# Routed experts with a scatter-add per pair: four accumulators in DRAM and two chains in place of two accumulators and one chain

## The chip, the cores and the metric

The kernel runs on one core of a Trainium2 chip. The metric is the device time of one execution in microseconds (us), from start to end, on that core. The engines are TensorE (PE in the profile, PEld its weight loads), VectorE (DVE), ScalarE (ACT), GpSimd (POOL) and SyncE (SP), which runs a queue of DMA issues only.

## What is computed

One layer on 2048 tokens (2 sequences of 1024) of width 256, all in float32: a layer norm, then a linear attention block and a mixture of experts on the normalised rows, both added to the input. Cut to what matters here:

```python
xn = layernorm(x)                                        # 2048 x 256
# attention: one vector A per sequence, no softmax
Q, K, V = split(xn @ W_in.T + b_in);  Q, K = rope(Q), rope(K)
A = sum over tokens of (K / |K|) * V
att = (A * Q) @ W_out.T + b_out + xn
# experts: 64 of them, 6 per token, at most 64 tokens each
scores = softmax(xn @ gate_w.T);  topk_w, topk_idx = top_k(scores, 6)
buf_tok, buf_w = for each expert its first 64 tokens and their scores (empty slots: token T, weight 0)
gx  = xn[buf_tok]                                        # gather: 64 experts x 64 rows
gu  = gx @ gate_up_proj[e];  g, u = split(gu);  hid = silu(g) * u
eo  = (hid @ down_proj[e]) * buf_w
routed = zeros(T + 1, 256).at[buf_tok].add(eo)[:T]       # scatter-add
shared = (silu(xn @ shared_gate.T) * (xn @ shared_up.T)) @ shared_down.T
out = x + att + routed + shared
```

## The kernel before

The tokens are 16 tiles of 128 rows. A first stage (about 70 us) normalises them, writes the normalised rows and then their 64 scores into a DRAM table `token_rows` (SP, lines 382 to 399), computes logits, top-6 and the slot lists of the experts, and starts the QKV products. After the row writes and the score writes SP issues the weights of the first three pairs and then zeros for the sums (lines 400 to 407).

The main loop takes the 64 experts as 32 pairs; the two experts of a pair lie in partitions 0 to 63 and 64 to 127. Each engine has its own program of the loop, with this path for pair i:

- GpSimd, line 525: an indirect DMA gathers 128 rows of `token_rows` into `gx[i % 4]`, six pairs ahead; it waits until pair i-4's rows have been transposed.
- TensorE: two transposes of the rows (line 825), the up products of both experts (line 896), a transpose of `hid` (line 911), the down products (line 941). ScalarE copies and applies silu, VectorE makes `hid` (line 1144).
- VectorE, line 1151 in `output(i)`: copies the 128 x 256 result into `eo[i % 4]`, once the scatter of pair i-4 is done.
- GpSimd, line 557: an indirect DMA adds the 128 rows of `eo[i % 4]` into `expert_sums` in DRAM, at the rows in `to_row[:, i]`.
- SP (lines 369 to 377, 408): loads weights three pairs ahead.

Other work is laid into the loop by hand, in a list `FILL` per pair: QKV projections (pairs 1 to 5; `inverse_norms` on GpSimd and `accumulate` on VectorE belong to them), the shared expert (pairs 6 to 24), Q transposes and the output projection (pairs 24 to 31). All engines keep program order.

A token can be chosen by both experts of a pair, so the two halves of a scatter go to two different accumulators of 2048 + 64 rows in `expert_sums`: `base` (lines 443 to 445) sets the row offset of each half. Scatters of different pairs can hit the same row of one accumulator, so they follow one another strictly:

```python
549                    pool.wait_ge(scattered, 16 * i)
...
556                        pool.wait_ge(scattered, 16 * NP)
```

The last pair is split in two scatters (lines 552 to 556), both into the second accumulator, so that the first one is complete one step earlier. At the end SP reads the first accumulator into `q` in eight parts of 256 KB (line 417) as soon as the first 31 scatters are done and the last Q tile is transposed; VectorE adds the parts to `x` (line 1241). After the last scatter SP reads the second accumulator into a ring of six places in `w_raw` (line 423), VectorE adds it (line 1246), and ScalarE's queue writes each part of the output (line 709).

Of the kernel before, what the change touches and what calls it, by code (L numbers as in the profile page):

```python
# [35 lines left out]
P = 128  # L36
# [17 lines left out]
SUMROWS = T + CAP  # L54
# [13 lines left out]
RING = 6  # L68
# [18 lines left out]


# [21 lines left out]
def build(nc, X, W_in, b_in, W_out, b_out, gate_w, gate_up, down, sh_gate, sh_up, sh_down,  # L110
# [32 lines left out]
    with ExitStack() as ctx:  # L143
# [40 lines left out]
        base = sb("base", [P, 1])  # L184
        base_last = sb("base_last", [P, 1])
        to_last = sb("to_last", [CAP, 1], U32)
# [12 lines left out]
        padc = sb("padc", [P, NP])  # L199
        from_row = sb("from_row", [P, NP], U32)  # L200
# [34 lines left out]
        xn = q  # L235
        bias = gx[:, :, :].rearrange("p r c -> p (r c)")[:, 0:QKV + D]
# [81 lines left out]
        scattered = sem("scattered")  # L318
        sum_in = [sem(f"sum_in{g}") for g in range(NT // PART)]
        sum1_in = [sem(f"sum1_in{g}") for g in range(NT // PART)]  # L320
# [38 lines left out]
        def _(sp):  # L359
# [37 lines left out]
            for n in range(NG):  # L397
                sp.wait_ge(scores_ok, n + 1)
                sp.dma_start(rows_d[:, TG * n:TG * n + TG, D:ROW], scores[:, TG * n:TG * n + TG, :]).then_inc(scores_out, 16)
# [3 lines left out]

            sp.wait_ge(vconst_ok, 1)
            for n in range(3):
                sp.dma_start(sums_p[:, share * n:share * n + share, :],
                             zeros[:, None, :].to_broadcast([P, share, D])).then_inc(zero_out, 16)
            for i in range(NW, NP):
                weights(i)

            sums_d = sums.rearrange("(s r) d -> s r d", s=2)
            sp.wait_ge(scattered, 16 * (NP - 1))
            sp.wait_ge(qt_ok, NT)
            for n in range(NT // PART):
                if n >= 6:
                    sp.wait_ge(half_sum, n - 3)
                sp.dma_start(q[:, PART * n:PART * n + PART, :],
                             sums_d[0, PART * P * n:PART * P * (n + 1), :].rearrange("(n p) d -> p n d", p=P)).then_inc(sum_in[n], 16)
            sp.wait_ge(scattered, 16 * (NP + 1))
            for n in range(NT // PART):  # L420
                if n >= RING:
                    sp.wait_ge(total_ok, n - RING + 1)
                sp.dma_start(w_raw[:, PART * (n % RING):PART * (n % RING) + PART, :],
                             sums_d[1, PART * P * n:PART * P * (n + 1), :].rearrange("(n p) d -> p n d", p=P)).then_inc(sum1_in[n], 16)
# [4 lines left out]
        def _(pool):  # L429
# [13 lines left out]
            done(pool.memset(base[0:P // 2, :], float(T)))  # L443
            done(pool.memset(base[P // 2:P, :], float(T + SUMROWS)))
            done(pool.memset(base_last[:, :], float(T + SUMROWS)))
# [95 lines left out]
            for i in range(NP):  # L541
# [6 lines left out]
                if i:  # L548
                    pool.wait_ge(scattered, 16 * i)

                parts = [(slice(0, P), to_row[:, i:i + 1])]
                if i == NP - 1:
                    parts = [(slice(0, CAP), to_row[0:CAP, i:i + 1]), (slice(CAP, P), to_last[:, :])]
                for at, index in parts:
                    if at.start:
                        pool.wait_ge(scattered, 16 * NP)
                    pool.indirect_dma_start(sums[:, :], bass.IndirectOffsetOnAxis(ap=index, axis=0),  # L557
                                            eo[at, i % 4, :], None, bounds_check=2 * SUMROWS - 1, oob_is_err=True,
                                            compute_op=ALU.add).then_inc(scattered, 16)
            pool.wait_ge(scattered, 16 * (NP + 1))  # L560


        @block.scalar
# [723 lines left out]
```

## Time and profile before

| | |
|---|---|
| time, median of 3 runs | 276.92 us (275.31 to 276.93) |
| span of the profiled execution, first to last instruction | 272.7 us |
| what lies around the span, by the three runs | 2.6 to 4.2 us |
| busy: PE, PEld, DVE, ACT, POOL | 191.6, 139.5, 160.4, 89.4, 137.8 us |
| DMA packets, bytes, mean rate | 43132, 46.66 MB, 171 GB/s |
| mean granted clock of TensorE | 0.861 of 2.4 GHz |

The profiled execution has no time of its own beside its span; the three runs stand for it. In the views times are microseconds from the start of the span, those marked ns aside. A row of the time view gives start, duration, engine, line of the kernel, operation, output and inputs, the number of instructions merged, and in brackets how long the engine was idle before and what ended that. L557 is line 557; SPq is a DMA issue on SP. A row of the windows view gives the window, its length, the busy time (and instructions) of PE, PEld, DVE, ACT and POOL, then TensorE's mean granted clock as a share of 2.4 GHz, the mean busy share of the 16 DMA engines, and what they moved in GB/s. The chain is followed back from the last instruction to what released each step; "issue" in it is time in which the engine waited for nothing that the profile shows.

### The profile page before, as it was taken

The page shows a single profiled execution, that of the slowest core. Times are in us where ns is not written, and L with a number is a line of the kernel's source. Part 1 is how long each engine was busy: PE and PEld are TensorE (multiplying, and loading weights), DVE is VectorE, ACT ScalarE, POOL GpSimd, SP SyncE. Part 2 cuts the span into 40 slices and gives each one's busy share as a digit, 9 for nine tenths or more (in the row PEclk, how much of TensorE's full clock was granted, in tenths as well). Part 3 has the DMA queues.
Part 4 walks back from the last instruction along what each step waited for, and adds up shares of the span by engine and source line. Part 5 has one row for each costly group of instructions (what it writes and reads, how often), then busy time and mean ns, then how long its engine had stood idle before and what let it go on. Part 6 is the DMA issues. An engine that isn't in the chain of part 4 may idle for free.

```text
span 272.7 us, 4023 instructions
## 1 busy us (share of the span) xinstructions
PE 191.6 (70%) x1153; PEld 139.5 (51%) x1153; DVE 160.4 (59%) x485; ACT 89.4 (33%) x293; POOL 137.8 (51%) x144
## 2 busy tenths in 40 slices
PE   7596668989698999779997788677697989000000
PEld 7384457968566776346664644544465857000000
DVE  7859986999737775457969163163364455101652
ACT  1579324695433344115233133124123322000000
POOL 2465635998867576455543563465464333332200
PEclk9959768999989999979999799799799899655555
DMA  6897000499627868677878567568667543227588
GB/s 203 280 312 227 21 19 21 101 285 378 221 88 179 202 171 195 165 163 210 231 164 228 128 175 201 145 159 207 154 138 213 111 111 35 23 30 189 160 288 314
DMA packets 43132, 46.66 MB, mean 171 GB/s; under 512 B 5412, under 2 KB 42086, under 8 KB 43112
## 3 DMA queue, kind: packets, MB, share of 16 engines
q1 hardware_dynamic: 34776, 34.88, 41.9%
q0 software_dynamic: 6160, 9.44, 19.5%
q10 hardware_dynamic: 2176, 2.10, 2.2%
q8 instruction: 9, 0.15, 0.2%
q14 instruction: 11, 0.09, 0.1%
HBM read 33.17 MB, written 13.24 MB: 170 GB/s over the span
## 4 chain that ended last, share of the span: by engine, by line
DMA 51%; PE 15%; issue 13%; POOL 9%; ACT 5%; DVE 4%; POOLq 1%; SPq 0%; DVEq 0%
DMA expert_sums<-eo,to_row 41%; DMA gx<-token_rows,from_row 3%; DMA w_raw<-expert_sums 3%; PE ps L737 3%; PE ps L798 2%; PE ps L806 2%; POOL kv L355 2%; PE ps L896 2%; DMA x<-in_L_attn_X_dram 1%; DMA expert_sums<-eo,to_last 1%; PE ps L883 1%; POOL k L344 1%; POOL rot_k L342 1%; POOL rot_k L341 1%; DVE stats L962 1%
## 5 line engine op out<-in xcount | busy, mean ns | idle before, releaser
L557 POOL DMA_INDIRECT expert_sums<-eo,to_row x32 | 51.7, 1617 | 72.8 <-DMA expert_sums<-eo,to_row 45.1
L525 POOL DMA_INDIRECT gx<-token_rows,from_row x32 | 34.3, 1072 | 9.7 <-issue 9.1
L653 ACT ACTIVATE gxT<-ps 128x256 f32<-128x256 f32 x32 | 12.4, 388 | 73.3 <-PE ps L911 71.7
L896 PE MATMUL ps<-gu,gxT 128*64 128x192 f32 x256 | 30.9, 367 | 0.0
L825 PE MATMUL ps<-ident,gx 128*128 128x128 f32 x64 | 16.7, 345 | 19.5 <-DMA gx<-token_rows,from_row 18.9
L825 PEld LDWEIGHTS ps<-ident,gx 128*128 128x128 f32 x64 | 10.1, 207 | 32.1 <-DMA gx<-token_rows,from_row 21.6
L1151 DVE COPY eo<-ps 128x256 f32<-128x256 f32 x32 | 13.5, 422 | 19.4 <-PE ps L941 11.9
L737 PE MATMUL ps<-wT_hi,xT_hi 128*128 128x512 f32 (+1 forms) x64 | 22.6, 354 | 0.0
L737 PE MATMUL ps<-wT_lo,xT_hi 128*128 128x512 f32 (+1 forms) x64 | 22.5, 352 | 0.0
L737 PE MATMUL ps<-wT_hi,xT_lo 128*128 128x512 f32 (+1 forms) x64 | 22.5, 352 | 0.0
L941 PE MATMUL ps<-dn,hidT 96*64 96x256 f32 x128 | 20.9, 405 | 0.0
L896 PEld LDWEIGHTS ps<-gu,gxT 128*64 128x64 f32 x256 | 16.7, 146 | 7.5 <-issue 4.9
L1144 DVE SCALAR_TENSOR_TENSOR hid<-sg,wsl,ps 128x96 f32<-128x96 f32 x32 | 10.0, 313 | 17.2 <-ACT sg L660 16.6
L1241 DVE TENSOR_TENSOR x<-x,q 128x512 f32<-128x512 f32 x8 | 5.5, 692 | 18.9 <-DMA q<-expert_sums 18.7
L1157 DVE TENSOR_TENSOR qT_lo<-ps,qT_hi 128x256 fp32r<-128x256 f32 x16 | 6.8, 424 | 13.9 <-ACT qT_hi L666 13.8
L737 PE MATMUL ps<-bias_hl,ones 128*128 128x512 f32 (+1 forms) x32 | 13.0, 405 | 2.1 <-ACT v L574 2.1
L570 ACT ACTIVATE q<-ps 128x256 f32<-128x256 f32 x16 | 6.1, 383 | 23.1 <-PE ps L737 23.1
L737 PEld LDWEIGHTS ps<-wT_hi,xT_hi 128*128 128x128 f32 x64 | 12.8, 200 | 1.5
L737 PEld LDWEIGHTS ps<-wT_lo,xT_hi 128*128 128x128 f32 x64 | 12.7, 198 | 1.6
L737 PEld LDWEIGHTS ps<-wT_hi,xT_lo 128*128 128x128 f32 x64 | 12.7, 198 | 1.6
L911 PE MATMUL ps<-ident,hid 128*96 128x128 f32 x32 | 9.4, 293 | 5.7 <-DVE hid L1144 5.7
L1123 DVE SCALAR_TENSOR_TENSOR acc<-kv,rnorm,acc 128x256 f32<-128x256 f32 x14 | 6.7, 482 | 10.5 <-issue 9.9
(167 smaller groups left out, 498.5 us busy)
## 6 DMA issues: line engine op xcount, KB each, us to landing
gu<-_L_ffn_gate_up_proj_dram SPq DMA_DIRECT2D x64, 192.0 KB
dn<-in_L_ffn_down_proj_dram SPq DMA_DIRECT2D x32, 192.0 KB, 3.4
expert_sums<-zeros SPq DMA_DIRECT2D x3, 1408.0 KB, 11.9
x<-in_L_attn_X_dram SPq DMA_DIRECT2D x4, 512.0 KB, 5.5
token_rows<-q SPq DMA_DIRECT2D x4, 512.0 KB, 4.6
q<-expert_sums SPq DMA_DIRECT2D x8, 256.0 KB, 4.0
w_raw<-expert_sums SPq DMA_DIRECT2D x8, 256.0 KB, 5.1
out_dram<-x ACTq DMA_DIRECT2D x8, 256.0 KB, 4.9
```

Source lines behind the costliest of these rows:

```text
L525: pool.indirect_dma_start(gx[:, i % 4, :], None, rows[:, :], bass.IndirectOffsetOnAxis(ap=from_row[:, i:i + 1], axis=0), bounds_check=T - ...
L557: pool.indirect_dma_start(sums[:, :], bass.IndirectOffsetOnAxis(ap=index, axis=0), eo[at, i % 4, :], None, bounds_check=2 * SUMROWS - 1, o ...
L653: act.activation(gxT[:, i % 2, :, :], ps[:, B_GXT, 0:D].rearrange("p (k c) -> p k c", k=KD), ACT.Copy).then_inc(gxT_ok, 1)
L737: mm = pe.matmul(o, a, b, start=(m == 0), stop=(m == len(mms) - 1))
L825: tr = pe.transpose(ps[:, B_GXT, 0:D][:, P * kd:P * kd + P], gx[:, i % 4, kd:D:KD], ident[:, :])
L896: mm = pe.matmul(ps[CAP * e:CAP * e + CAP, B_H, 0:2 * I], gxT[:, i % 2, kd, CAP * e:CAP * e + CAP], gu[:, i % NW, e, kd, :], start=(kd == ...
L911: pe.transpose(ps[0:I, B_GXT, D:D + P], hid[:, :], ident[:, :]).then_inc(ht_ok, 1)
L941: mm = pe.matmul(ps[CAP * e:CAP * e + CAP, B_EO[i % 2], 0:D], hidT[:, CAP * e:CAP * e + CAP], dn[:, i % NW, e, :], start=True, stop=True)
L1123: dve.scalar_tensor_tensor(out=acc[:, s, :], in0=kv[:, t % POOL_T, :], scalar=rnorm[:, t:t + 1], in1=acc[:, s, :], op0=ALU.mult, op1=ALU.a ...
L1144: dve.scalar_tensor_tensor(out=hid[:, :], in0=sg[:, :], scalar=wsl[:, i % 4:i % 4 + 1], in1=ps[:, B_H, I:2 * I], op0=ALU.mult, op1=ALU.mul ...
L1151: dve.tensor_copy(eo[:, i % 4, :], ps[:, B_EO[i % 2], 0:D]).then_inc(eo_ok, 1)
L1157: dve.tensor_tensor(qT_lo[:, t % 2, :, :], ps[:, B_QT[t % 2], 0:D].rearrange("p (k c) -> p k c", k=KD), qT_hi[:, t % 2, :, :].bitcast(F32) ...
```

## The change

`expert_sums` gets four accumulators instead of two: two chains with two halves each. Pair i goes to chain `i % 2`, the last three (29, 30, 31) all to chain 1, so chain 0 has 15 scatters and ends with pair 28, chain 1 has 17. Each chain has its own semaphore `sent[c]`, and a scatter waits only for the one before it on its chain. The last pair is no longer split. The sums are twice as many rows, so twice as many zeros are written; SP issues these, behind the first three weights, ahead of the score writes instead of behind them. At the end SP reads accumulators 0 and 1 (chain 0) into `q` and into the space of `xT_hi`, part by part in turn, and after chain 1 is done accumulators 2 and 3 into `q` and the space of `xT_lo`. VectorE adds all four; the first two parts of the first two accumulators are added before `output(31)`. The setup of `base` and the computation of `to_row` follow from it. The core of the diff:

```diff
-SUMROWS = T + CAP
+ACCROWS = T + CAP
+SUMROWS = 2 * ACCROWS
...
+LAST_ALONE = 3
...
+CHAIN = [i % 2 if i < NP - LAST_ALONE else 1 for i in range(NP)]
+SENT = [CHAIN[:i + 1].count(CHAIN[i]) for i in range(NP)]
...
-            for n in range(NG):
-                sp.wait_ge(scores_ok, n + 1)
-                sp.dma_start(rows_d[:, TG * n:TG * n + TG, D:ROW], scores[:, TG * n:TG * n + TG, :]).then_inc(scores_out, 16)
             weights(0)
             weights(1)
             weights(2)
             sp.wait_ge(vconst_ok, 1)
             for n in range(3):
                 sp.dma_start(sums_p[:, share * n:share * n + share, :],
                              zeros[:, None, :].to_broadcast([P, share, D])).then_inc(zero_out, 16)
+            for n in range(NG):
+                sp.wait_ge(scores_ok, n + 1)
+                sp.dma_start(rows_d[:, TG * n:TG * n + TG, D:ROW], scores[:, TG * n:TG * n + TG, :]).then_inc(scores_out, 16)
             for i in range(NW, NP):
                 weights(i)
-            sums_d = sums.rearrange("(s r) d -> s r d", s=2)
-            sp.wait_ge(scattered, 16 * (NP - 1))
+            sums_d = sums.rearrange("(a r) d -> a r d", a=4)
+            def read_back(a, n, into):
+                sp.dma_start(into[:, PART * n:PART * n + PART, :],
+                             sums_d[a, PART * P * n:PART * P * (n + 1), :].rearrange("(n p) d -> p n d", p=P)).then_inc(sum_in[a][n], 16)
+            sp.wait_ge(sent[0], 16 * CHAIN.count(0))
             sp.wait_ge(qt_ok, NT)
+            sp.wait_ge(shup_ok, 3 * NG)
             for n in range(NT // PART):
-                if n >= 6:
-                    sp.wait_ge(half_sum, n - 3)
-                sp.dma_start(q[:, PART * n:PART * n + PART, :],
-                             sums_d[0, PART * P * n:PART * P * (n + 1), :].rearrange("(n p) d -> p n d", p=P)).then_inc(sum_in[n], 16)
-            sp.wait_ge(scattered, 16 * (NP + 1))
+                read_back(0, n, q)
+                read_back(1, n, x_hi_f)
+            sp.wait_ge(sent[1], 16 * CHAIN.count(1))
             for n in range(NT // PART):
-                if n >= RING:
-                    sp.wait_ge(total_ok, n - RING + 1)
-                sp.dma_start(w_raw[:, PART * (n % RING):PART * (n % RING) + PART, :],
-                             sums_d[1, PART * P * n:PART * P * (n + 1), :].rearrange("(n p) d -> p n d", p=P)).then_inc(sum1_in[n], 16)
+                sp.wait_ge(half_sum, n + 1)
+                read_back(2, n, q)
+                read_back(3, n, x_lo_f)
...
-            done(pool.memset(base[0:P // 2, :], float(T)))
-            done(pool.memset(base[P // 2:P, :], float(T + SUMROWS)))
-            done(pool.memset(base_last[:, :], float(T + SUMROWS)))
+            for half in range(2):
+                rows_of = slice(CAP * half, CAP * half + CAP)
+                done(pool.memset(base[rows_of, :], float(T + ACCROWS * (2 + half))))
+                done(pool.memset(base[rows_of, 0:NP - LAST_ALONE:2], float(T + ACCROWS * half)))
...
-                if i:
-                    pool.wait_ge(scattered, 16 * i)
-                parts = [(slice(0, P), to_row[:, i:i + 1])]
-                if i == NP - 1:
-                    parts = [(slice(0, CAP), to_row[0:CAP, i:i + 1]), (slice(CAP, P), to_last[:, :])]
-                for at, index in parts:
-                    if at.start:
-                        pool.wait_ge(scattered, 16 * NP)
-                    pool.indirect_dma_start(sums[:, :], bass.IndirectOffsetOnAxis(ap=index, axis=0),
-                                            eo[at, i % 4, :], None, bounds_check=2 * SUMROWS - 1, oob_is_err=True,
-                                            compute_op=ALU.add).then_inc(scattered, 16)
-            pool.wait_ge(scattered, 16 * (NP + 1))
+                if SENT[i] > 1:
+                    pool.wait_ge(sent[CHAIN[i]], 16 * (SENT[i] - 1))
+                pool.indirect_dma_start(sums[:, :], bass.IndirectOffsetOnAxis(ap=to_row[:, i:i + 1], axis=0),
+                                        eo[:, i % 4, :], None, bounds_check=2 * SUMROWS - 1, oob_is_err=True,
+                                        compute_op=ALU.add).then_inc(sent[CHAIN[i]], 16)
+            for c in range(2):
+                pool.wait_ge(sent[c], 16 * CHAIN.count(c))
...
-            n = step(dve.scalar_tensor_tensor(out=to_row[:, NP - 1:NP], in0=padc[:, NP - 1:NP], scalar=base_last[:, :],
-                                              in1=keyc[:, NP - 1:NP], op0=ALU.add, op1=ALU.subtract))
+            n = step(dve.tensor_tensor(tokb[:, :], base[:, :], keyc[:, :], ALU.subtract))
             n = step(dve.tensor_scalar(from_row[:, :], tokf[:, :], float(T - 1), None, ALU.min))
-            done(dve.scalar_tensor_tensor(out=to_row[:, 0:NP - 1], in0=padc[:, 0:NP - 1], scalar=base[:, :], in1=keyc[:, 0:NP - 1],
-                                          op0=ALU.add, op1=ALU.subtract))
-            done(dve.tensor_copy(to_last[:, :], to_row[CAP:P, NP - 1:NP]))
+            dve.wait_ge(vstep, n)
+            done(dve.tensor_tensor(to_row[:, :], tokb[:, :], padc[:, :], ALU.add))
...
-                    dve.wait_ge(scattered, 16 * (i - 3))
+                    dve.wait_ge(sent[CHAIN[i - 4]], 16 * SENT[i - 4])
...
+            def add_sums(a, n, part):
+                s = slice(PART * n, PART * n + PART)
+                dve.wait_ge(sum_in[a][n], 16)
+                return dve.tensor_tensor(x[:, s, :], x[:, s, :], part[:, s, :], ALU.add)
+            def add_first(n):
+                done(add_sums(0, n, q))
+                add_sums(1, n, x_hi_f).then_inc(half_sum, 1)
             add_dense(NT - 2)
+            add_dense(NT - 1)
+            dve.wait_ge(dadd_ok, NT)
+            add_first(0)
+            add_first(1)
             output(NP - 1)
-            add_dense(NT - 1)
-            dve.wait_ge(dadd_ok, NT)
+            for n in range(2, NT // PART):
+                add_first(n)
             for n in range(NT // PART):
-                s = slice(PART * n, PART * n + PART)
-                dve.wait_ge(sum_in[n], 16)
-                dve.tensor_tensor(x[:, s, :], x[:, s, :], q[:, s, :], ALU.add).then_inc(half_sum, 1)
-            for n in range(NT // PART):
-                s = slice(PART * n, PART * n + PART)
                 dve.wait_ge(half_sum, n + 1)
-                dve.wait_ge(sum1_in[n], 16)
-                dve.tensor_tensor(x[:, s, :], x[:, s, :], w_raw[:, PART * (n % RING):PART * (n % RING) + PART, :],
-                                  ALU.add).then_inc(total_ok, 1)
+                done(add_sums(2, n, q))
+                add_sums(3, n, x_lo_f).then_inc(total_ok, 1)
```

## Rows read from the trace of the kernel before

**Rows 1.** The page's chain that ended last: by engine, by line

```profile
DMA 51%; PE 15%; issue 13%; POOL 9%; ACT 5%; DVE 4%; POOLq 1%; SPq 0%; DVEq 0%
DMA expert_sums<-eo,to_row 41%; DMA gx<-token_rows,from_row 3%; DMA w_raw<-expert_sums 3%; PE ps L737 3%; PE ps L798 2%; PE ps L806 2%; POOL kv L355 2%; PE ps L896 2%; DMA x<-in_L_attn_X_dram 1%; DMA expert_sums<-eo,to_last 1%; PE ps L883 1%; POOL k L344 1%; POOL rot_k L342 1%; POOL rot_k L341 1%; DVE stats L962 1%
```

**Rows 2.** The chain in time: start us, us, what

```profile
105.79 6.31 DMA expert_sums<-eo,to_row
...
242.56 3.79 DMA expert_sums<-eo,to_row
...
247.17 5.48 DMA expert_sums<-eo,to_row
...
253.41 3.90 DMA expert_sums<-eo,to_last
```

**Rows 3.** GpSimd's instructions in time: start us, us, what [idle before]

```profile
69.80 1.31 POOL L525 DMA_INDIRECT gx<-token_rows,from_row  x1 [0.36 <-issue]
...
83.88 1.11 POOL L525 DMA_INDIRECT gx<-token_rows,from_row  x1 [0.30 <-issue]
85.30 1.67 POOL L557 DMA_INDIRECT expert_sums<-eo,to_row  x1 [0.30 <-issue]
```

**Rows 4.** The pair loop and its dense start as windows: length, busy time by engine

```profile
81.20:231.40 150.20, 127.43 (x817) 86.30 (x813) 84.64 (x268) 45.29 (x152) 79.69 (x66) 0.94 0.68 167
...
85.00:113.00 28.00, 25.73 (x161) 17.82 (x161) 19.13 (x69) 10.15 (x41) 17.34 (x19) 1.00 0.77 197
```

**Rows 5.** TensorE's waits: in total, times, longest

```profile
PE ps L825 <- DMA gx<-token_rows,from_row: 18.9, 12, 2.9
...
PE ps L911 <- DVE hid L1144: 5.7, 5, 2.0
```

**Rows 6.** TensorE in time: first gather, one gather wait, last pairs

```profile
73.66 0.67 PE L825 MATMUL ps<-ident,gx 128*128 128x128 f32 x2 [2.27 <-DMA gx<-token_rows,from_row]
...
148.09 0.65 PE L941 MATMUL ps<-dn,hidT 96*64 96x256 f32 x4
151.43 0.50 PE L825 MATMUL ps<-ident,gx 128*128 128x128 f32 x2 [2.69 <-DMA gx<-token_rows,from_row]
...
157.08 0.65 PE L941 MATMUL ps<-dn,hidT 96*64 96x256 f32 x4
...
223.42 0.65 PE L941 MATMUL ps<-dn,hidT 96*64 96x256 f32 x4
...
228.03 0.38 PE L869 MATMUL ps<-ident,q 128*128 128x128 f32 x2
...
231.38 0.65 PE L941 MATMUL ps<-dn,hidT 96*64 96x256 f32 x4
```

**Rows 7.** The end in time: SP's read-backs and VectorE's adds

```profile
246.37 7.70 SPq L417 DMA_DIRECT2D q<-expert_sums  x8
...
249.40 1.31 DVE L1241 TENSOR_TENSOR x<-x,q 128x512 f32<-128x512 f32 x2 [16.07 <-DMA q<-expert_sums]
...
256.99 0.69 DVE L1241 TENSOR_TENSOR x<-x,q 128x512 f32<-128x512 f32 x1 [0.58 <-DMA q<-expert_sums]
257.32 4.66 SPq L423 DMA_DIRECT2D w_raw<-expert_sums  x8
```

**Rows 8.** Stretches of the end as windows; DMA share and GB/s stand last

```profile
248.00:250.00 2.00, 0.00 (x0) 0.00 (x0) 0.60 (x1) 0.00 (x0) 0.60 (x1) 0.50 1.00 299
...
266.00:268.00 2.00, 0.00 (x0) 0.00 (x0) 0.90 (x2) 0.00 (x0) 0.00 (x0) 0.50 1.09 384
```

**Rows 9.** SP's queue in time: last row write, zeros

```profile
22.80 0.46 SPq L384 DMA_DIRECT2D token_rows<-q  x1
...
55.42 8.85 SPq L406 DMA_DIRECT2D expert_sums<-zeros  x3
```

**Rows 10.** Windows of the start: before the first scores, and during the zeros

```profile
25.00:45.00 20.00, 13.16 (x55) 10.57 (x54) 16.76 (x75) 7.22 (x30) 9.74 (x9) 0.74 0.12 33
...
62.00:66.00 4.00, 4.00 (x25) 3.38 (x23) 3.80 (x7) 1.75 (x8) 3.61 (x8) 1.00 1.08 378
```

More of the change, by code:

```diff
@@ L67 @@
 PART = 2
-RING = 6
+LAST_ALONE = 3
 B_CHUNK = (0, 1)
@@ L183, in build @@
         cpart = sb("cpart", [P, 1])
-        base = sb("base", [P, 1])
-        base_last = sb("base_last", [P, 1])
-        to_last = sb("to_last", [CAP, 1], U32)
+        base = sb("base", [P, NP])
         best = sb("best", [P, NT, 8])
@@ L199, in build @@
         padc = sb("padc", [P, NP])
+        tokb = sb("tokb", [P, NP])
         from_row = sb("from_row", [P, NP], U32)
@@ L235, in build @@
         xn = q
+        x_hi_f = xT_hi[:, :, :].bitcast(F32).rearrange("p k (n d) -> p (k n) d", d=D)
+        x_lo_f = xT_lo[:, :, :].bitcast(F32).rearrange("p k (n d) -> p (k n) d", d=D)
         bias = gx[:, :, :].rearrange("p r c -> p (r c)")[:, 0:QKV + D]
@@ L317, in build @@
         eo_ok = sem("eo_ok")
-        scattered = sem("scattered")
-        sum_in = [sem(f"sum_in{g}") for g in range(NT // PART)]
-        sum1_in = [sem(f"sum1_in{g}") for g in range(NT // PART)]
+        sent = [sem(f"sent{c}") for c in range(2)]
+        sum_in = [[sem(f"sum{a}_in{g}") for g in range(NT // PART)] for a in range(4)]
         half_sum = sem("half_sum")
@@ L1232, in _ @@
                         add_dense(t - 2)
+            def add_sums(a, n, part):
[5 more added lines that the diff above has]
+                add_sums(1, n, x_hi_f).then_inc(half_sum, 1)
             add_dense(NT - 2)
-            output(NP - 1)
             add_dense(NT - 1)
             dve.wait_ge(dadd_ok, NT)
-            for n in range(NT // PART):
-                s = slice(PART * n, PART * n + PART)
-                dve.wait_ge(sum_in[n], 16)
-                dve.tensor_tensor(x[:, s, :], x[:, s, :], q[:, s, :], ALU.add).then_inc(half_sum, 1)
-            for n in range(NT // PART):
-                s = slice(PART * n, PART * n + PART)
+            add_first(0)
+            add_first(1)
+            output(NP - 1)
+            for n in range(2, NT // PART):
+                add_first(n)
+            for n in range(NT // PART):
                 dve.wait_ge(half_sum, n + 1)
-                dve.wait_ge(sum1_in[n], 16)
-                dve.tensor_tensor(x[:, s, :], x[:, s, :], w_raw[:, PART * (n % RING):PART * (n % RING) + PART, :],
-                                  ALU.add).then_inc(total_ok, 1)
+                done(add_sums(2, n, q))
+                add_sums(3, n, x_lo_f).then_inc(total_ok, 1)
 _INS = ['L0_attn_X', 'L0_attn_W_in', 'L0_attn_b_in', 'L0_attn_W_out', 'L0_attn_b_out', 'L0_ffn_gate_w',
```

## The prediction

> **What bounds the kernel now.** I read the profile in five views. First the chain that ended last, by engine and line: half of the span is DMA, and 41% is one line, the scatter-add of `eo` into `expert_sums` (line 557); no compute line has more than 3% [rows 1]. Then the same chain in time: a scatter lands 3.79 us after its start where nothing else moves, 6.31 us beside weights and gathers, and 0.8 us later the next one starts, because line 549 makes each wait for the one before [rows 2]. From the first start at 85.30 to the last full one at 247.17 there are 31 steps in 161.9 us, 5.22 us each. GpSimd is not the reason: its two indirect DMAs with their gaps take 1.11 + 0.30 + 1.67 + 0.30 = 3.4 us a pair [rows 3].
>
> Third, TensorE. From the down product of pair 0 to that of pair 31 it needs 150.2 us, and is busy for 127.4 of them at a mean granted clock of 0.94 of 2.4 GHz [rows 4]. Its idle time is the chain seen from elsewhere: it waits 18.9 us, in 12 waits, for gathers (gather i+6 stands behind scatter i-1 on GpSimd), and 5.7 us for `hid` from VectorE, which had waited for `rnorm`, also behind a scatter on GpSimd [rows 5]. One such wait, 2.69 us at 151.43, makes a pair of 9.0 us, from 148.09 to 157.08 [rows 6]; the wait is about half of what this pair takes above 4 us, and matmuls at the lower granted clock behind it are part of the rest.
>
> Fourth, the end: TensorE starts its last product at 231.38, but the last full scatter starts at 247.17 and the second half of pair 31 at 253.41. From there it is 3.9 us of landing and 15.4 us of read-back, adds and output [rows 2, 7].
>
> **The change, part by part.**
>
> *Two chains.* Scatter i now waits for scatter i-2. Two pairs of TensorE's time must then hold one landing and one restart: 4.6 us with little traffic, 7.1 us with the slowest landing [rows 2]. Behind the waiting scatter on GpSimd stand gather i+7 and, in the first pairs, `rnorm`; TensorE and VectorE wait for these. What is late next is TensorE itself. Its work at full clock is 127.4 x 0.94 = 119.8 us. Of its 22.8 us of idle time I take away the gather waits, 18.9 less the 2.3 of the first one, which lies before the loop [rows 5, 6], so 16.6, and 3 of the 5.7 us for `hid`; about 3 stay. That makes 123 us for 31 steps, 3.97 us each. So a chain has 7.9 us for its 4.6 to 7.1, and GpSimd 3.97 for its 3.4 [rows 3]: neither binds on the mean, though neither has much air in the short pairs. The DMA engines: in the dense window from 85 to 113 us they were busy 0.77 x 28 / 6 scatters = 3.6 us a pair, 90% of 3.97 [rows 4]; that is stretched by their own contention, since 0.89 MB a pair at the 384 GB/s of a full stretch are 2.3 us [rows 8]. For this, and for VectorE (84.6 us busy in the loop, in lumps), I add 3 us of new stalls; between 0 and 12 is possible. The loop takes 126 us instead of 150.2.
>
> *Zeros.* Four accumulators are 8.65 MB of zeros, 4.33 MB more. They move on SP ahead of the score writes, after weights 0 to 2. There the DMA was nearly empty (33 GB/s from 25 to 45 us [rows 10]); SP's last row write is at 22.8 [rows 9]. Weights and zeros, 10.4 MB at 378 GB/s, the rate that the zeros now reach [rows 10], are 27.5 us: done at about 51. SP itself stands in these issues (8.85 us of issue now for half as much [rows 9]) and the score writes queue behind them, to land by 56; the first gather starts at 69.80, when GpSimd is done with its rotations [rows 3]. So it costs nothing, with 14 us of cover; at 299 GB/s [rows 8] it would end at 59, still under cover; without it each microsecond would go onto the start of all gathers. The zeros no longer end just ahead of the first gathers, which TensorE awaits for 2.3 us [rows 6]: I credit 0.9 us, between 0 and 1.5.
>
> *Indices.* Four memsets for three on GpSimd at 1.7 us, and one VectorE step fewer before `index_ok`; both lie under the loads and under GpSimd's rotations until 69.8. Nothing.
>
> *The start of the end.* The last down product then starts at 81.2 - 0.9 + 126 = 206.3; call that time E. In the loop 25 us are saved. Pair 31 is no longer split, which takes away the step from 247.17 to 253.41, 6.2 us. Pairs 29, 30 and 31 run one behind another on chain 1. TensorE's last two steps are 8.0 us together, 223.42 to 231.38 [rows 6], two chain steps 9.2 to 12.5 [rows 2], so the chain falls behind a little: scatter 29 starts at E-6.8 and lands at E-2.9; 30 starts at E-2.2 and, beside read-backs, lands 5.5 us later [rows 2] at E+3.3; 31 can start at E+4.0. In the VectorE program `output(31)` now stands behind `add_first(0)` and `add_first(1)`, that is behind the landing of four read-backs of 256 KB and four adds. SP may issue them when the last q transpose is done, E-3.3 as now (228.03 against 231.38) [rows 6]; a read-back lands 3.0 us after its issue [rows 7], four of them by about E+2.4; the adds of 0.7 us end at E+3.7 and the copy at E+4.2. The order costs 0.3 us here; if these read-backs are held up, every microsecond goes onto the end. Scatter 31 starts at E+4.3 and lands at E+9.8. Before, the last landing was 25.9 us behind the last product (257.3 - 231.4): 16 us saved.
>
> *Four accumulators to read.* 4.2 MB are read in place of 2.1 before the last landing. At 299 GB/s beside a scatter [rows 8] they take 14 us from E-2.5, so to E+11.5: just too long, so the last 0.5 MB or so stand ahead of the second half in the queue. The second half is also 4.2 MB where 2.1 were, and `out` is 2.1 as before. Behind the last landing the kernel now needs 15.4 us for 4.2 MB [rows 7, 8]. Another 2.1 MB cost 5.5 us at 384 GB/s and 7.0 at 299; I take 6.1, and with the 1.5 us left over from the first half and a second add of 0.7 us on the last part I take 8.3: 23.7 us. SP's waits for `total_ok` are gone with the ring of six; its new ones for `half_sum` are met long before, since the first half's adds end with its landings. The 16 adds of the second half, 11.7 us, run beside the transfers. The end is E+33.5.
>
> **Sum.** 206.3 + 33.5 = 240 us of span against 272.7: 25 from the loop, 16 from the end of the chain, 8.3 given back in the read-back. The runs shown (275.31 to 276.93) are 2.6 to 4.2 us over the span of the profiled execution; with the median's 4.2 the time is 244 us, and I say 245.
>
> **Rivals.**
>
> *The loop gains half.* Three limits lie close together: DMA engines up to 3.6 us a pair, GpSimd 3.4, VectorE's lumps. If a pair takes 4.35 us instead of the 126 / 31 = 4.06, the loop is 9 us longer and the kernel takes 254. For it speaks the 90% [rows 4]; against it that this share comes with contention in it.
>
> *The end eats more.* If read-backs run at the 200 GB/s of the first eight now (2.1 MB in 10.5 us from 246.4 to 257) [rows 7], the first 4.2 MB end at E+18.5 instead of E+11.5 and the second half takes some 3 us longer: +10, 255. Against it: those eight waited for VectorE from the seventh on, and shared with a scatter only part of the time.
>
> *The second chain doesn't fly beside the first.* If a scatter's completion is held until the other chain's writes are in, the landing doubles and a pair takes what it takes now. Row: no landing in the trace is over 6.31 us, but no two scatters were ever in flight together, so the trace can't exclude it [rows 2]. At 5.2 us a pair the last scatter would start at 84.4 + 31 x 5.22 = 246.2; 5.5 of landing and 23.7 give 275.4 of span, 280: slower by 1%. The point from which it is slower than before is a landing of about 9.5 us (5.13 a pair, so 10.3 for two, less 0.8); at 10.5 us it is 5.65 a pair and 293. The Trainium skill, page "DMA: Bandwidth & Descriptors", section "Queues, rings and completion order", says that the increment of a DMA's semaphore lands only after every earlier write of that DMA engine, across its queues; that speaks against two chains, since each scatter's completion would include the other's writes and the weights' before it. The 6.31 us beside weights against 3.79 alone agrees with it in direction. By that rule alone the landing is long by the writes ahead of it, some microseconds, and not double, so it gets a small chance.
>
> *Delayed gathers.* If the score writes came behind the zeros by more than the 14 us of cover, the kernel starts late by the rest; at most 2 us by the numbers above, inside the range.
>
> **How the numbers follow.** My forecast 0.66 (239 to 250), half the loop 0.17 (254), a longer end 0.11 (255), no second chain 0.06 (280 or more). The range that holds 8 in 10 reaches from 238, which is no new stalls and the cheap end (3 and 3 us), to 256. About 1% is what a measurement of this kernel tells from no change. Faster by over 1% are the first three, 0.94; within 1% 0.02; slower 0.04.
>
> **What would show it.** Right: the scatters' share of the chain falls from 41% to the last three or four, and a TensorE line or the read-backs lead it; two scatters in flight, starts about 4 us apart; the gather waits of TensorE under 4 us; the clock of the loop near 1.0; the last down product at 203 to 210; 33 to 35 us from it to the end, with DMA full. Wrong: landings over 7 us (the chain binds still), gather waits that stay (GpSimd or DMA binds), a `zeros` landing after 60 us, `output(31)` over 5 us behind the last product (the order of the read-backs costs), or a second half that takes over 26 us.

## The result and the profile after

The changed kernel takes 242.55 us (median of 4 runs, 242.1 to 242.69); the kernel before took 276.41 us beside it (4 runs, 275.31 to 276.93). The ratio is 0.885, its 95% interval 0.878 to 0.893. The forecast was 245.0 us with a range of 238 to 256. The profiled execution took 242.43 us with a span of 240.6.

The first thing to look at is the page's chain that ended last, by engine and by line:

```profile
PE 45%; DVE 12%; DMA 10%; issue 9%; POOL 9%; SPq 7%; ACT 6%; DVEq 0%; POOLq 0%; ACTq 0%
PE ps L739 9%; PE ps L898 7%; SPq L418 7%; PE ps L943 5%; PE ps L861 4%; DMA xT_lo<-expert_sums 4%; PE ps L885 4%; PE ps L827 4%; PE ps L839 3%; PE ps L800 3%; DMA xT_hi<-expert_sums 3%; DMA expert_sums<-eo,to_row 2%; PE ps L871 2%; POOL kv L359 2%; PE ps L808 2%
```

The scatter had 41% of this chain [rows 1] and has 2%. TensorE leads with 45%; behind it come the read-backs (L418 and the DMAs into `xT_hi` and `xT_lo`, 14% together) and VectorE with 12%. The pair loop as a window, and its densest part, with the same columns as in [rows 4]:

```profile
81.80:205.80 124.00, 119.28 (x815) 81.29 (x811) 83.69 (x268) 45.07 (x152) 84.99 (x69) 1.00 0.85 210
113.00:165.00 52.00, 50.99 (x328) 32.53 (x324) 34.61 (x109) 18.07 (x56) 39.13 (x31) 1.00 0.92 232
```

150.2 us have become 124.0. TensorE is busy for 119.28 of them, and its clock is at 2.4 GHz throughout (1.00, where it was 0.94): with its stops the lower clock has gone too. What is left of the two waits of TensorE in [rows 5]:

```profile
PE ps L913 <- DVE hid L1144: 3.5, 5, 1.3
...
PE ps L827 <- DMA gx<-token_rows,from_row: 2.0, 1, 2.0
```

Of 12 gather waits one is left, the first, ahead of the loop. GpSimd's part of a dense stretch shows why. In time, as in [rows 3]:

```profile
148.97 1.58 POOL L558 DMA_INDIRECT expert_sums<-eo,to_row  x1 [0.31 <-issue]
150.86 1.06 POOL L533 DMA_INDIRECT gx<-token_rows,from_row  x1 [0.30 <-DMA expert_sums<-eo,to_row]
152.22 1.58 POOL L558 DMA_INDIRECT expert_sums<-eo,to_row  x1 [0.31 <-issue]
...
204.29 1.54 POOL L558 DMA_INDIRECT expert_sums<-eo,to_row  x1 [3.03 <-DMA expert_sums<-eo,to_row]
211.81 1.78 POOL L558 DMA_INDIRECT expert_sums<-eo,to_row  x1 [5.97 <-DMA expert_sums<-eo,to_row]
```

In this stretch two scatters start 3.25 us apart, which is GpSimd's own time for a scatter and a gather (the 3.4 us of the forecast); over all 31 steps, from 85.89 to 211.81, they start 4.06 us apart. GpSimd waits for a landing three times in all, 10.7 us, and 9.0 of these are the last two scatters. The end in time, TensorE's last down product, SP's first read-back of either half, VectorE's copy for the last pair and its last add:

```profile
205.84 0.65 PE L943 MATMUL ps<-dn,hidT 96*64 96x256 f32 x4
...
202.93 0.38 SPq L418 DMA_DIRECT2D q<-expert_sums  x1
...
218.57 0.36 SPq L418 DMA_DIRECT2D q<-expert_sums  x1
...
209.92 0.42 DVE L1151 COPY eo<-ps 128x256 f32<-128x256 f32 x1
...
237.34 0.69 DVE L1236 TENSOR_TENSOR x<-x,xT_lo 128x512 f32<-128x512 f32 x1 [0.22 <-DMA xT_lo<-expert_sums]
```

And the same stretch as windows, DMA share and GB/s last:

```profile
215.00:217.00 2.00, 0.00 (x0) 0.00 (x0) 1.91 (x4) 0.00 (x0) 0.00 (x0) 0.50 1.10 383
217.00:219.00 2.00, 0.00 (x0) 0.00 (x0) 1.34 (x2) 0.00 (x0) 0.00 (x0) 0.50 0.64 135
219.00:221.00 2.00, 0.00 (x0) 0.00 (x0) 0.69 (x1) 0.00 (x0) 0.00 (x0) 0.50 0.66 201
...
227.00:229.00 2.00, 0.00 (x0) 0.00 (x0) 1.93 (x4) 0.00 (x0) 0.00 (x0) 0.50 1.09 384
```

The read-back runs at some 384 GB/s twice, with a hole from 217 to 225 between. Up to 218.57 the reason is the landing of scatter 31: the first half has nearly arrived, and the second may not start before. Behind 218.57 the second half is on its way, at 200 to 250 GB/s only; no run shows what holds it there.

### The profile page after: what moved, and what is told of

The parts are those of the page before. It is cut to its first block, busy times and chain, and to the rows that moved or that the text cites. A ratio compares the mean times of both kernels' runs of the same rounds, so it can differ in the third digit from the quotient of the medians.

```text
span 240.6 us, 4070 instructions
## 1 busy us (share of the span) xinstructions
PE 185.1 (77%) x1153; PEld 136.0 (57%) x1153; DVE 170.2 (71%) x500; ACT 89.2 (37%) x293; POOL 137.7 (57%) x144
## 4 chain that ended last, share of the span: by engine, by line
PE 45%; DVE 12%; DMA 10%; issue 9%; POOL 9%; SPq 7%; ACT 6%; DVEq 0%; POOLq 0%; ACTq 0%
PE ps L739 9%; PE ps L898 7%; SPq L418 7%; PE ps L943 5%; PE ps L861 4%; DMA xT_lo<-expert_sums 4%; PE ps L885 4%; PE ps L827 4%; PE ps L839 3%; PE ps L800 3%; DMA xT_hi<-expert_sums 3%; DMA expert_sums<-eo,to_row 2%; PE ps L871 2%; POOL kv L359 2%; PE ps L808 2%
## 5 line engine op out<-in xcount | busy, mean ns | idle before, releaser
L558 POOL DMA_INDIRECT expert_sums<-eo,to_row x32 | 52.2, 1632 | 32.8 <-DMA expert_sums<-eo,to_row 10.7
L533 POOL DMA_INDIRECT gx<-token_rows,from_row x32 | 35.0, 1094 | 13.1 <-issue 6.7
L898 PE MATMUL ps<-gu,gxT 128*64 128x192 f32 x256 | 27.9, 339 | 0.0
L898 PEld LDWEIGHTS ps<-gu,gxT 128*64 128x64 f32 x256 | 15.6, 137 | 6.6 <-issue 4.3
L827 PE MATMUL ps<-ident,gx 128*128 128x128 f32 x64 | 16.1, 332 | 2.6 <-DMA gx<-token_rows,from_row 2.0
L1236 DVE TENSOR_TENSOR x<-x,q 128x512 f32<-128x512 f32 x16 | 11.0, 690 | 6.3 <-DMA q<-expert_sums 6.2
L1071 DVE MAX8 cand<-eo 128x8 f32<-128x1024 f32 x8 | 9.8, 1224 | 3.0 <-ACT eo L638 2.8
```

The costliest lines, as they stand in the source:

```text
L533: pool.indirect_dma_start(gx[:, i % 4, :], None, rows[:, :], bass.IndirectOffsetOnAxis(ap=from_row[:, i:i + 1], axis=0), bounds_check=T - ...
L827: tr = pe.transpose(ps[:, B_GXT, 0:D][:, P * kd:P * kd + P], gx[:, i % 4, kd:D:KD], ident[:, :])
L898: mm = pe.matmul(ps[CAP * e:CAP * e + CAP, B_H, 0:2 * I], gxT[:, i % 2, kd, CAP * e:CAP * e + CAP], gu[:, i % NW, e, kd, :], start=(kd == ...
L1071: done(dve.max(cand[:, 8 * r:8 * r + 8], keyT[:, :]))
L1236: return dve.tensor_tensor(x[:, s, :], x[:, s, :], part[:, s, :], ALU.add)
```

## The experiments

**Only the overlap taken away (one_chain).** Four accumulators, the early zeros, the unsplit last pair and the double read-back stay; each scatter also waits for the one before it.

```diff
                 if SENT[i] > 1:
                     pool.wait_ge(sent[CHAIN[i]], 16 * (SENT[i] - 1))
+                if i:
+                    pool.wait_ge(sent[CHAIN[i - 1]], 16 * SENT[i - 1])
```

> Here each scatter also waits for the landing of the one before it, whichever accumulators that one writes: four accumulators, early zeros, alternate pairs and the double read-back stay, only the overlap of two scatters goes. Theory 1 (the 25 us of the loop come from two scatters in flight): scatters start 5.0 to 5.3 us apart again, the loop from the first to the last down product takes 145 to 152 us instead of 124, TensorE waits for gathers again, and the time is 270 to 280 us, that is the kernel before or slower by some us, since the last pair is unsplit and twice as much is read back. Rival (most of the gain comes with the zeros, the unsplit last pair or the later read-backs, and the landing was not what bound the loop): the loop stays under 132 us and the time under 252.

Measured: 282.35 us, ratio to the kernel before 1.025 (1.018 to 1.033). Its loop as a window:

```profile
82.60:233.30 150.70, 127.19 (x815) 85.82 (x811) 84.10 (x267) 45.27 (x152) 77.75 (x66) 0.94 0.68 166
```

And TensorE's gather waits (total, times, longest):

```profile
PE ps L829 <- DMA gx<-token_rows,from_row: 20.6, 12, 3.1
```

That is the loop of before in every column: length, TensorE's busy time, the clock, the DMA share and the 12 waits. So the whole gain of the loop is two scatters in flight, and everything else in the change together, on one chain, costs some 7 us (282.35 against 275.63 for the kernel before on that chip). The time is 2 us above the range of Theory 1, since the end is worth more than thought: from the last down product (232.79) to the end of the span (280.6) it needs 47.8 us, with two chains 34.8. Of the 40 us between the two spans the loop, from the first down product to the last, is 26.4 (150.4 against 124.0), the end 13 and the start 0.5.

The landings of the scatters tell whether the chains disturb each other; minimum, median and maximum, first of this kernel, then of the changed one (its repeat, below):

```profile
DMA to landing us min/median/max: 3.7/4.1/6.9
```

```profile
DMA to landing us min/median/max: 3.8/4.9/7.4
```

The median grows by 0.8 us with a second scatter in flight and busier engines. The Trainium skill (page "DMA: Bandwidth & Descriptors", section "Queues, rings and completion order") lets a semaphore's increment land only behind every earlier write of its DMA engine. The longer landing has that direction, but nothing like a doubling, and a chain has about 8 us for it. The end of this kernel shows a stronger effect on a landing. These are its last three scatters in the chain; the read-backs of the first half go out from 239.03 to 248.82, and by 255 to 257 the engines are down to 11 GB/s:

```profile
239.85 6.30 DMA expert_sums<-eo,to_row
...
247.00 6.56 DMA expert_sums<-eo,to_row
...
254.40 3.98 DMA expert_sums<-eo,to_row
```

The first two start while read-backs are queued and take 6.3 and 6.6 us; the third starts when these are nearly through and takes 4.0.

**The zeros back behind the score writes (zeros_old).**

```diff
+            for n in range(NG):
+                sp.wait_ge(scores_ok, n + 1)
+                sp.dma_start(rows_d[:, TG * n:TG * n + TG, D:ROW], ...)
             weights(0)
...
             for n in range(3):
                 sp.dma_start(sums_p[...], zeros[...]).then_inc(zero_out, 16)
-            for n in range(NG):
-                sp.wait_ge(scores_ok, n + 1)
-                sp.dma_start(rows_d[:, TG * n:TG * n + TG, D:ROW], ...)
```

> The score writes go back ahead of the first weights and the zeros, the rest of the change stays. Theory 1 (early zeros are free, and late ones would run beside the first gathers until about 78 us): the first TensorE transposes of the loop come 1 to 4 us later, 243.5 to 247. Rival (the early zeros, 26 us of full DMA, slow the first stage, whose first gather starts 1.15 us later than in the kernel before): first gather back at 69.8 us and 241 to 242.

Measured: 246.3 us (246.01 to 247.97) against 242.43 (241.33 to 242.78) for the changed kernel on the same chip. TensorE's first gather wait in time:

```profile
77.86 0.67 PE L827 MATMUL ps<-ident,gx 128*128 128x128 f32 x2 [5.96 <-DMA gx<-token_rows,from_row]
```

And the ten microseconds ahead of it as a window:

```profile
60.00:70.00 10.00, 9.43 (x54) 8.16 (x55) 8.06 (x17) 5.76 (x22) 9.03 (x17) 1.00 1.07 372
```

The zeros now fill the DMA engines up to the first gather, and TensorE waits 5.96 us for it instead of 1.81 on this chip: the early place of the zeros is worth 3 to 4 us (3.1 at the first down product, 85.39 for 82.27, and 3.9 by the times). It is what keeps twice the zeros off the first gathers, as the forecast said. In the kernel before, with half the zeros late, TensorE waited 2.27 us there [rows 6], so the early place hides the new zeros and has little else to gain. The rival has a part in it all the same: the first gather starts at 70.33 us here and at 71.44 in the changed kernel on this chip. "The start", below, takes this up.

**The order of adds and copy (copy_first).** The copy for the last pair ahead of the first two parts' adds.

```diff
             dve.wait_ge(dadd_ok, NT)
+            output(NP - 1)
             add_first(0)
             add_first(1)
-            output(NP - 1)
```

> output(31) goes ahead of the first four adds, so that nothing on VectorE stands before the copy of the last pair. Theory 1 (scatter 31 waits for the landing of scatter 30 beside the read-backs, and the copy is ready before that): scatter 31 still starts 5.5 to 6.2 us behind the last down product and the time stays within 0.5 us of the control, 242 to 243. Rival (the order of the adds holds the end): scatter 31 starts 2 to 4 us earlier and the time falls by as much, 239 to 240.5.

Measured: 243.41 us (242.46 to 243.69), ratio 0.885 (0.879 to 0.891), no gain on the 242.43 of the changed kernel on this chip. The copy and the last two scatters:

```profile
206.97 0.42 DVE L1151 COPY eo<-ps 128x256 f32<-128x256 f32 x1 [0.22 <-PE ps L943]
...
204.56 1.54 POOL L558 DMA_INDIRECT expert_sums<-eo,to_row  x1 [2.94 <-DMA expert_sums<-eo,to_row]
211.97 1.89 POOL L558 DMA_INDIRECT expert_sums<-eo,to_row  x1 [5.87 <-DMA expert_sums<-eo,to_row]
```

The copy comes 3 us earlier and scatter 31 at the same time: it waits for the landing of scatter 30, some 6.6 us behind its start (211.97 less 0.8 for the restart, less 204.56), beside the read-backs. The place of the copy costs nothing.

**The last pair alone on the second chain (alone_1).** Scatter 31 then waits for 29 alone.

```diff
-LAST_ALONE = 3
+LAST_ALONE = 1
```

with the copy first, as above.

> Only pair 31 leaves the alternation (pair 30 goes to chain 0), and its copy stands ahead of the adds. Scatter 31 then waits for scatter 29, long landed, but chain 0 ends with pair 30, so the read-backs of the first half start some 4 us later. Theory 1 (bytes bound the end: 10.5 MB at about 380 GB/s and a gap of 2 to 3 us between the halves, which would now close): 239 to 241.5. Rival (the end is the landing of the last scatter and the start of the read-backs, each late microsecond counts): 244 to 247.

Measured: 241.94 us (240.39 to 242.65), not to be told from the changed kernel (241.33 to 242.78 on this chip), 0.4 us above the range of Theory 1 and clear of the rival's. Scatter 31 and the first read-back in time:

```profile
207.66 1.54 POOL L558 DMA_INDIRECT expert_sums<-eo,to_row  x1 [2.86 <-DVE eo L1151]
...
207.09 0.38 SPq L418 DMA_DIRECT2D q<-expert_sums  x1
```

Windows of the end, where the changed kernel has its hole:

```profile
217.00:219.00 2.00, 0.00 (x0) 0.00 (x0) 1.95 (x4) 0.00 (x0) 0.00 (x0) 0.50 1.09 385
219.00:221.00 2.00, 0.00 (x0) 0.00 (x0) 1.89 (x3) 0.00 (x0) 0.00 (x0) 0.50 1.09 382
```

Scatter 31 starts 4 us earlier and the hole is gone, but chain 0 now ends with scatter 30 and the read-backs start 4 us later. Both halves and `out` are 10.5 MB, 27 us at 384 GB/s, and here the engines move 376 to 385 GB/s without a break from 213 to 235. The end is limited in the main by these bytes; moving the hole from their middle to their front gains next to nothing.

**The last two on the second chain (last_two).** Even pairs now on chain 1, odd ones on chain 0 up to 29; 30 and 31 on chain 1. Reads start with 29's landing, and 30 has only 28 ahead of it on its chain, which has long landed.

```diff
-LAST_ALONE = 3
+LAST_ALONE = 2
-CHAIN = [i % 2 if i < NP - LAST_ALONE else 1 for i in range(NP)]
+CHAIN = [(i + 1) % 2 if i < NP - LAST_ALONE else 1 for i in range(NP)]
-                done(pool.memset(base[rows_of, 0:NP - LAST_ALONE:2], ...))
+                done(pool.memset(base[rows_of, 1:NP - LAST_ALONE:2], ...))
```

with the copy first, as above.

> Odd pairs on the first chain up to 29, even pairs and the last two (30 and 31) on the second, and the copy of pair 31's result stands ahead of the adds of the read-backs: scatter 30 no longer waits for 29, and the first chain ends with 29, so that the first read-backs start about 1.5 us later. Theory 1 (the end is limited by bytes, with a hole while the last scatter lands): scatter 30 starts at 202.5 to 203.5 instead of 204.3, scatter 31 at 209 to 210.5 instead of 211.9, the second half's read-backs go out at 215 to 217 instead of 218.6 and meet the end of the first half's, and the time is 239 to 241.5 us. Rival (the start of the first read-backs sets the end, so their delay eats what the last scatter gains): 242 to 244.

Measured: 240.24 us (239.96 to 242.15, 6 runs), ratio 0.876 (0.871 to 0.881). Its last two scatters and the first read-back of each half:

```profile
202.27 1.54 POOL L558 DMA_INDIRECT expert_sums<-eo,to_row  x1 [2.12 <-DVE eo L1151]
209.37 1.93 POOL L558 DMA_INDIRECT expert_sums<-eo,to_row  x1 [5.56 <-DMA expert_sums<-eo,to_row]
...
202.34 0.38 SPq L418 DMA_DIRECT2D q<-expert_sums  x1
...
216.62 0.36 SPq L418 DMA_DIRECT2D q<-expert_sums  x1
```

The last down product is at 204.72 here and at 205.84 in the changed kernel. Counted from it, the read-backs start 0.5 us later than there, scatter 31 starts 1.3 us earlier and the second half 0.8 us earlier. That run and the changed kernel's were on different chips; beside each other on one chip:

> The changed kernel once more, beside the next one on the same chip. Both theories: 241.5 to 243 us; the granted clock from 30 to 45 us, 0.50 in four profiles with early zeros and 0.61 to 0.69 in three others with the same zeros, can come out anywhere between, if it is a matter of the execution and not of the kernel.

> The version with the last two pairs on the second chain, beside the changed kernel on the same chip. Theory 1 (it needs 1.8 us less from the last down product to the end, 33.2 against 35.0, and the rest of its 2.2 us was the clock at the front): 1.5 to 2.5 us under the changed kernel, with the last down product to the end at 33 to 33.5 us. Rival (all of it was the clock at the front, and the end differs by chance): within 1 us of it.

Measured: 242.34 us (241.4 to 243.61) and 241.06 us (240.13 to 242.47), 6 runs each: 1.3 us, between the two theories. From last down product to end the profiles show 33.5 and 34.4 us for this version, 35.0 and 35.5 for the changed kernel: 1.1 to 1.5 us of the end are gained, and the rest of the first difference, 2.2 us across two chips, is no more than the front differs between executions (below). It is the best version tried, about 0.5% under the changed kernel, though the six times of one and of the other overlap.

**The changed kernel again (control).**

> The changed kernel as it is, beside the other runs of this call: 242.5 us, last down product at about 205.8 us, scatter 31 started 6.0 us behind it, first gather near 70.95 us.

Measured: 242.43 us (241.33 to 242.78), ratio 0.8815 (0.875 to 0.888). The last down product is at 205.84, scatter 31 starts 6.1 us behind it, and the first gather at 71.44.

**How full the DMA engines are (more_1, more_3, more_1b, more_2b).** The forecast left open whether a share of 0.9 is a limit. First one or three more loads of 192 KB a pair on SP, each into its own buffer, behind a wait for the buffer's last load.

```diff
             for i in range(NW, NP):
                 weights(i)
+                for r in range(1):
+                    if 1 * (i - NW) + r:
+                        sp.wait_ge(more_in, 16 * (1 * (i - NW) + r))
+                    sp.dma_start(sd_raw[:, :, :], gate_up[2 * i + r % 2].rearrange("(p k) n -> p k n", k=KD)).then_inc(more_in, 16)
```

> From pair 3 on each pair loads one expert's gate and up weights (192 KB) once more, into a buffer that nobody reads: about 0.85 MB a pair become 1.05. Theory 1 (the DMA engines' 0.92 share in the loop has contention in it, and their limit is the 384 GB/s of full stretches, so 2.7 us of a pair's 4.0): the loop stays within 2 us of 124 and the time is 242 to 245. Rival (the share is real, the engines are nearly full): a pair needs 3.6 x 1.05 / 0.85 = 4.4 us, the loop takes 10 us more, and the time is 250 to 256.

> The same with three such loads a pair into three buffers: about 1.45 MB a pair. Theory 1: at 384 GB/s these are 3.8 us of a pair's 4.0, the limit is reached but hardly passed; landings of gathers and scatters get longer (over 7 us), the loop takes 126 to 145 us and the time is 244 to 264. Rival (the share is real): 3.6 x 1.45 / 0.85 = 6.1 us a pair, the loop takes over 175 us, and the time is over 290.

Measured: 247.46 us (two runs, 247.00 and 247.93) and 270.32 us (267.70 and 272.95), both between the theories. Neither is a clean answer. SP's waits in the first:

```profile
SPq L417 <- DMA sd_raw<-_L_ffn_gate_up_proj_dram: 32.9, 20, 3.4
```

SP stood for the landing of the extra load with the next weights behind it: the experiment had added a wait as well as bytes. In more_3 SP stood 33.7 us in 46 such waits. With two buffers by turns SP waits for the extra loads no longer than 0.2 us in all, and only the bytes remain; the second version loads two experts (`gate_up[2 * i:2 * i + 2]`) in one DMA.

```diff
+                if i > NW + 1:
+                    sp.wait_ge(more_in[i % 2], 16 * ((i - NW) // 2))
+                sp.dma_start(..., gate_up[2 * i:2 * i + 1]...).then_inc(more_in[i % 2], 16)
```

> One extra load of 192 KB a pair again, but into two buffers by turns, so that SyncE waits for the load of two pairs ago and not for the last one: in the first try it stood 32.9 us in 20 such waits, with the next weights behind it. Theory 1 (the loop lengthened by 6 us through these waits, and the DMA engines have room for 1.05 MB in a pair's 4.0 us): the loop stays within 2 us of 124, TensorE's waits for weights at the up products go, and the time is 242 to 244.5. Rival (the DMA engines themselves are what lengthened it): the loop takes 129 to 131 us again and the time is 247 to 249.

> Two experts' weights (384 KB) a pair in one such load, into two buffers by turns: about 1.24 MB a pair. With three loads a pair the loop moved 287 GB/s with a DMA share of 1.04, its limit. Theory 1 (that rate is the limit of this mix): 1.24 MB at 287 to 300 GB/s are 4.1 to 4.3 us a pair, so 128 to 135 us of loop, and 246 to 254 us. Rival (three loads were slow by the three issues on SyncE, and the engines have more): the loop stays under 126 us and the time under 245.

Measured: 243.02 and 253.39 us (two runs each; the changed kernel on this chip 242.34). The loops of more_1b, and of more_2b, and a stretch of more_2b:

```profile
82.20:206.10 123.90, 119.34 (x819) 81.35 (x815) 83.33 (x267) 45.34 (x154) 85.17 (x69) 1.00 0.97 257
```

```profile
81.50:215.70 134.20, 124.16 (x819) 84.89 (x815) 84.18 (x268) 45.40 (x154) 85.52 (x69) 0.96 1.01 280
...
150.00:170.00 20.00, 17.90 (x119) 12.30 (x120) 8.81 (x27) 6.26 (x20) 13.19 (x10) 1.00 1.11 302
```

Theory 1 holds both times. At 257 GB/s and a share of 0.97 the loop has its old length; at 280 it is 10 us longer, and three loads a pair reached 287 (share 1.04 over 150 us). These two are means over a whole loop; in stretches of 15 to 20 us between 150 and 210, with a share of 1.08 to 1.11, more_2b and more_3 move 293 to 310 GB/s. So this mix of gathers, scatters and weights goes to some 300 GB/s where it is dense, and the changed loop's 210 are about 70% of that: room for one more load of 192 KB a pair, not for two.

## Why the prediction was right

The mechanism held at the steps that carry the sum, but for one: what scatter 31 waits for at the end. The span came out at 240.6 us for the forecast 239.8, with the loop 2.0 us shorter, the start 1.5 and the end 1.3 longer. That these nearly cancel is partly luck; what is left of the 2.5 us between 245 and 242.55 lies around the span and in taking 245 for 244.

**The loop.** Forecast 126 us from 119.8 of full-clock work and 6 of stalls, measured 124.0 from 119.28 and 4.7. The step that read TensorE's work as busy time by granted clock was right within 0.5 us, and the stalls (3 us that stay and 3 new ones, these between 0 and 12) were the term set too high. That the loop is the second scatter in flight and nothing else, one_chain shows. The rival in which the second chain doesn't fly is out: landings rose by 0.8 us. The rival of half the gain is out as well, and the extra loads show how near it was: at 1.24 MB a pair, where the loop has 0.89, it loses 10 us.

**The start.** I credited 0.9 us and the first down product came at 81.85 instead of 80.3. The other profiles with the same zeros have it between 80.2 and 82.5. The bytes were out of the way in time: the DMA engines are down to 6 GB/s from 58 to 60 us, 11 us ahead of the first gather at 70.95. But TensorE's granted clock in the first stage was 0.51 from 30 to 45 us in this execution, almost all of it at 1.2 GHz. Its window, that of last_two with the same zeros, and that of zeros_old with late ones:

```profile
30.00:45.00 15.00, 12.04 (x43) 9.79 (x42) 11.55 (x54) 4.17 (x20) 7.27 (x7) 0.51 1.09 366
```

```profile
30.00:45.00 15.00, 11.81 (x51) 9.67 (x50) 11.83 (x55) 4.94 (x22) 7.79 (x7) 0.68 1.08 362
```

```profile
30.00:45.00 15.00, 11.88 (x50) 9.67 (x49) 12.52 (x58) 4.31 (x21) 7.86 (x8) 0.66 0.09 19
```

Four profiles have 0.66 to 0.69 in this window, two with late zeros (before and zeros_old) and two with early ones, and their first gather starts between 69.7 and 70.3. The other ten, all with early zeros, have 0.50 to 0.61 and start it between 70.2 and 71.6. So early zeros need not cost anything, and the zeros alone don't set the clock: the changed kernel had 0.50 on one chip and 0.61 on another, with the DMA engines equally full. But the lower clock and the later gather were seen only with them, so a mean cost of some 0.8 us (70.9 against 70.1) is not excluded. In the changed kernel and in last_two TensorE stands idle from 26 to 28 us and works in pieces behind it. In last_two its clock is back at 2.4 GHz from 34 to 36 us; in the changed kernel it stays at 1.2 GHz from 28 to 44. What decides that, and why the front moves by 2 us between executions, stays open.

**The end of the chain.** "Scatter 31 starts at E+4.3 and lands at E+9.8" was wrong by 1.7 and 2.9 us. I had let the copy decide, with "the order costs 0.3 us"; copy_first shows that it costs nothing, and that the landing of scatter 30 decides. For that I took 5.5 us, the landing of a scatter beside read-backs before [rows 2]. I had called the one at 247.17 the last full scatter; it is the first half of the split pair 31, 64 rows, with one accumulator's eight read-backs on the way, and the last full one starts at 242.56. A full one beside sixteen takes 6.7 us, and 31's landing is as long again (211.81 to 218.57). How much of the 1.2 us is the rows and how much the read-backs, no run separates.

**The second half.** Forecast 23.7 us, measured 22.0 (218.57 to 240.6): the late landing let the first half all but finish before, so the 1.5 us of left-over first half that I had charged were not there. From the last product to the end it is 34.8 us for 33.5: the landing comes 2.9 us late, and 1.7 of these come back behind it. The stretch is limited in the main by its bytes, as alone_1 shows.

**Around the span.** 4.2 us was the difference between the median of before and the span of one execution. The profiled execution of the changed kernel has 1.8 (242.43 less 240.6), and so has every execution here for which both are known, 1.75 to 1.87 us, those of the kernel before among them. This is the largest part of the miss: with 1.8 the forecast of 240 us would have been 242. An execution's time is compared with its own span; the median of others adds their scatter.

## What to carry to other kernels

When accumulating DMAs wait for one another's landing, a second accumulator set is bought with zeros and read-back bytes; it pays if the engine behind it has idle time and lower clock to give back, and both are read from one window: busy time times granted clock, and the stalls that stay, make the loop to come. Put the price (zeros, read-back) where the DMA engines are empty, and at the end ask first how many bytes must still move, then which landing opens them. Whether DMA engines with a busy share of 0.9 have room is told by adding loads that nobody needs, and these must not bring a wait of their own. Before the landing of one DMA is taken as a price for another, check that both move the same rows.

## What the runs showed of the hardware that was not expected

One scatter of 128 KB lands in 3.7 us at best, 4.1 at the median of one chain, 4.9 at that of two, and 6.7 beside sixteen read-backs: its landing goes with what else is in the engines, while its issue takes 1.5 to 2.1 us of GpSimd in all of them. The DMA engines deliver 384 GB/s in a pure read-back and some 300 in the loop's mix, both at shares over 1.0, so the share alone doesn't tell the rate that is left. A burst of read-backs does not start at full rate: after 218.57 it ran at 201 GB/s and reached 384 only in the window from 227. And TensorE's granted clock from 30 to 45 us is 0.50 to 0.69 for the same work from one execution to the next.
